# Ranking the edges of a graph beside a spectral tower: sizes, places and pacing of the ranking work

**Profiler page.** The page is one execution under the profiler, slowest core; times in us unless marked ns, Lnnn a source line. Parts: engine busy times, 40 slices in busy tenths (PEclk is TensorE's granted clock), DMA queues, the critical chain, the costliest instruction groups (busy, mean ns, idle before and its releaser), DMA issues. The chain is left out here.

```text
span 10946.3 us, 156350 instructions
## 1 busy us (share of the span) xinstructions
PE 8748.7 (80%) x62276; PEld 5333.8 (49%) x62276; DVE 7006.8 (64%) x9390; ACT 4467.7 (41%) x10421; POOL 5559.9 (51%) x5677
## 2 busy tenths in 40 slices
PE   4999899999999098748888888887667578888847
PEld 2666566666666066432222222223332467777742
DVE  5868778820000189943499999996354558777753
ACT  1333333333343033323377878774233323323212
POOL 0000777777777500017655555555437167777760
PEclk7999899989999599859999999998768589999967
DMA  5000100010010000010000000000000032222320
GB/s 187 21 20 22 34 22 23 22 36 22 21 32 23 9 20 22 4 39 1 1 2 2 2 2 2 2 2 1 1 1 1 13 46 57 58 53 53 61 54 8
DMA packets 273722, 274.66 MB, mean 25 GB/s; under 512 B 204823, under 2 KB 231135, under 8 KB 267170
## 3 DMA queue, kind: packets, MB, share of 16 engines
q1 hardware_dynamic: 91458, 242.92, 6.7%
q0 software_dynamic: 181536, 21.74, 3.5%
HBM read 203.28 MB, written 60.99 MB: 24 GB/s over the span
## 5 line engine op out<-in xcount | busy, mean ns | idle before, releaser
L2399 POOL DMA_INDIRECT sorted<-by_row_rows,by_row_idx x2112 | 2052.8, 972 | 2659.3 <-SPq L62 1121.4
L2485 POOL DMA_INDIRECT sorted<-r_rows,r_pos x2112 | 2052.5, 972 | 1707.0 <-PE bank L597 1064.3
L2065 DVE TENSOR_TENSOR a_top<-bank,a_k 128x2048 f32<-128x2048 f32 x896 | 1972.4, 2278 | 7.8 <-ACT a_qs L2120 6.9
L2780 PE MATMUL bank<-g_tab,g_hot 128*128 128x256 f32 x6336 | 1458.1, 394 | 298.4 <-issue 181.1
L2764 POOL DMA_INDIRECT g_g<-table,g_el x1320 | 1309.1, 992 | 402.3 <-issue 402.3
L2780 PEld LDWEIGHTS bank<-g_tab,g_hot 128*128 128x128 f32 x6336 | 1251.2, 198 | 505.1 <-issue 193.0
L578 PE MATMUL bank<-f_space,f_proj 128*128 128x512 f32 x2048 | 982.6, 603 | 379.0 <-DVE f_qa L780 376.7
L2267 PE MATMUL bank<-a_top,sc_pick_row 128*32 128x512 f32 x7168 | 950.6, 614 | 309.7 <-DVE a_top L2065 293.9
L2474 DVE TENSOR_TENSOR_SCAN r_work<-r_hit,r_base 128x528 f32<-128x528 bf16 x772 | 1017.2, 1318 | 27.6
L780 DVE TENSOR_TENSOR f_qa<-f_qa,bank 128x512 f32<-128x512 f32 x128 | 82.2, 683 | 1471.4 <-PE bank L587 1278.0
L2113 ACT ACTIVATE a_over<-a_k,a_qs 128x64 f32<-128x64 f32 x4096 | 1021.4, 337 | 0.0
(11 more groups left out here) (573 smaller groups left out, 12989.1 us busy)
## 6 DMA issues: line engine op xcount, KB each, us to landing
f_wm<-folded SPq DMA_DIRECT2D x16, 4608.0 KB
g_near<-near SPq DMA_DIRECT2D x198, 256.0 KB, 6.4
sorted<-r_rows,r_pos POOLq DMA_INDIRECT x2112
sorted<-by_row_rows,by_row_idx POOLq DMA_INDIRECT x2112, 2.1
states<-g_st SPq DMA_DIRECT2D x33, 768.0 KB, 4.0
g_g<-table,g_el POOLq DMA_INDIRECT x1320, 2.6
fp_raw<-t_modes SPq DMA_DIRECT2D x4, 2304.0 KB, 15.4
folded<-fp_turned SPq DMA_DIRECT2D x16, 576.0 KB, 9.1
```

The source lines that it names most:

```text
L2065: v.tensor_tensor(top[:, n % RD].rearrange("p q (h s) -> p q h s", s=S), q, kk, ALU.max).then_inc(top_done, 1)
L2399: p.indirect_dma_start(out=self.dst, out_offset=bass.IndirectOffsetOnAxis(ap=self.idx[:, k:k + 1], axis=0), in_=self.rows[:, k, :], in_off ...
L2485: p.indirect_dma_start(out=self.dst, out_offset=bass.IndirectOffsetOnAxis(ap=self.pos[:, k // PART_STEPS, at:at + 1], axis=0), in_=self.ro ...
L2780: last = pe.matmul(out, hot[:, n % HB, k, j * P:(j + 1) * P], by_near[:, k, :, 0:HD * EX], start=(k == 0), stop=(k == NEAR - 1))
```

**Starting point.**

- time, median of three: 10940.16 us
- span of the profiled execution: 10946.3 us
- PE busy: 8748.7 us, 80%
- DVE busy: 7006.8 us, 64%
- ACT busy: 4467.7 us, 41%
- POOL busy: 5559.9 us, 51%
- sends of the first pass, POOL (L2485): x2112, 2052.5 us busy
- scans of the ranks, DVE (L2474): x772, 1017.2 us busy

**Reference program.**

```python
h = fno(x, ...)                                  # _L0_tok_ref, 4 spectral layers, 128 images of 64x64
h = h + l0_attention(layernorm(h)); h = h + experts0(layernorm(h))
h = h + l1_attention(layernorm(h)); h = h + experts1(layernorm(h))
h = h + l2_attention(layernorm(h)); h = h + experts2(layernorm(h))
h = h + l3_attention(layernorm(h))
# last layer
src = concatenate([edge_index[0], loops]); dst = concatenate([edge_index[1], loops])   # 262144 edges and one loop per node
e = leaky_relu(a_src[src] + a_dst[dst])
alpha = exp(e - segment_max(e, dst)[dst]) / segment_sum(...)[dst]
agg = segment_sum(h[src] * alpha, dst)           # becomes the gate of the last experts
```

**Modification.** The first pass has five parts of 220, 352, 484, 528 and 528 columns instead of four of 528. How many items stand before each add is planned from an assumed free time of DVE in each chunk (slot_us) and an assumed cost of each item, instead of by fixed counts. 21 of the 128 first counts move to the prelude. The sends lose their waits on PE's progress and wait only for their part's positions and rows. The second pass loads its rows into two buffers and is planned in the same way from chunk 50 on; what the plan can't place before the tower's last add is split: 8 items after that add (TAIL_ITEMS), 14 in the stage that loads the tokens (TOKEN_ITEMS), and the rest (LATE_ITEMS), one third of an item per step, in the loop of the first expert layer. The positions stay in on-chip memory, so the first expert layer's fetch of them is gone. The diff, cut to its core:

```diff
+                early = iter(range(EARLY_COUNTS))
+
+                def count_some(n):
+                    for i in itertools.islice(early, n):
+                        ranks.count(v, c, i, COLS)
+
+                count_some(5)
...
+                    if l in (1, 2):
+                        count_some(8 if l == 1 else EARLY_COUNTS - 18)
...
-    send_at = lambda k: FIRST_SEND + 11 * k // 2
-    row_done_at = lambda part: next(n for n in range(ROW_CHUNK, UNITS * CHUNKS) if rank_items(n)[1] >= COLUMN_ITEMS + (2 + part) * ROW_BINS)
+    columns, by_rows = column_plan(), row_plan()
+    placed_at = [next(n for n in range(UNITS * CHUNKS) if columns[n + 1] >= COLUMN_FIRST + (part + 1) * P) for part in range(COLUMN_PARTS)]
+    row_done_at = [next(n for n in range(UNITS * CHUNKS) if by_rows[n + 1] >= ROW_FIRST + (part + 1) * ROW_BINS) for part in range(ROW_PARTS - 1)]
+    column_offset_at = next(n for n in range(UNITS * CHUNKS) if columns[n + 1] >= COLUMN_FIRST)
+    row_offset_at = next(n for n in range(UNITS * CHUNKS) if by_rows[n + 1] >= ROW_FIRST)
...
-                        done = PART_STEPS * (part - 1)
+                        done = COLUMN_CUTS[part - 1] // STEP_COLS
                         for j in range(HD_SENDS):
                             sp.wait_ge(sent[j], 16 * STEP_COLS * len(range(j, done, HD_SENDS)))
-                    sp.dma_start(ranks.rows[:, part % 2], ranks.edges[:, part * QC:(part + 1) * QC, :]).then_inc(rows_in[part % 2], 16)
+                    lo, hi = COLUMN_CUTS[part:part + 2]
+                    sp.dma_start(ranks.rows[:, part % 2, 0:hi - lo], ranks.edges[:, lo:hi, :]).then_inc(rows_in[part % 2], 16)
...
                 def nodes(part):
                     if part == 0:
                         sp.wait_ge(scattered, 1)
-                        sp.wait_ge(place_out, 16 * PARTS)
-                    else:
-                        sp.wait_ge(nodes_used, part)
-                    sp.dma_start(ranks.rows[:, 0], ranks.by_column[:, part * QC:(part + 1) * QC, :]).then_inc(nodes_in, 16)
+                        sp.wait_ge(place_out, 16 * COLUMN_PARTS)
+                    if part >= 2:
+                        sp.wait_ge(nodes_used, part - 1)
+                    lo, hi = ROW_CUTS[part:part + 2]
+                    sp.dma_start(ranks.rows[:, part % 2], ranks.by_column[:, lo:hi, :]).then_inc(rows_in[part % 2], 16)
...
-                for k in range(SEND_STEPS):
-                    p.wait_ge(placed, k // PART_STEPS + 1)
-                    p.wait_ge(rows_in[k // PART_STEPS % 2], 16 * (k // PART_STEPS // 2 + 1))
-                    p.wait_ge(y_done, send_at(k) + 1)
-                    ranks.send(p, k, 0, STEP_COLS // 2, sent[k % HD_SENDS])
-                    p.wait_ge(y_done, send_at(k) + 4)
-                    ranks.send(p, k, STEP_COLS // 2, STEP_COLS, sent[k % HD_SENDS])
+                for part in range(COLUMN_PARTS):
+                    lo, hi = COLUMN_CUTS[part:part + 2]
+                    p.wait_ge(placed, part + 1)
+                    p.wait_ge(rows_in[part % 2], 16 * (part // 2 + 1))
+                    for k in range(lo // STEP_COLS, hi // STEP_COLS):
+                        ranks.send(p, part, k * STEP_COLS, (k + 1) * STEP_COLS, sent[k % HD_SENDS])

...
+                def column_item(k):
+                    if k < P:
+                        ranks.count(v, c, k, COLS)
+                        if k == P - 1:
+                            v.sem_inc(counted, 1)
+                    elif k < COLUMN_FIRST:
+                        v.wait_ge(summed, 1)
+                        ranks.offsets(v, c, P, 0)
+                        v.sem_inc(based, 1)
+                    else:
+                        part, i = divmod(k - COLUMN_FIRST, P)
+                        lo, hi = COLUMN_CUTS[part:part + 2]
+                        ranks.rank(v, c, lo, hi, i)
+                        if i == P - 1:
+                            c.link(v.tensor_copy(ranks.pos[:, lo:hi], ranks.posf[:, 0:hi - lo]))
+                            v.sem_inc(placed, 1)
+
+                def row_item(k):
+                    if k < ROW_PARTS:
+                        lo, hi = ROW_CUTS[k:k + 2]
+                        v.wait_ge(rows_in[k % 2], 16 * (len(range(k % 2, COLUMN_PARTS, 2)) + k // 2 + 1))
+                        ranks.row_key(v, c, lo, hi, k % 2)
+                        v.sem_inc(nodes_used, 1)
+                    elif k < ROW_PARTS + ROW_BINS:
+                        i = k - ROW_PARTS
+                        ranks.count(v, c, i, COLS)
+                        if i == ROW_BINS - 1:
+                            v.sem_inc(counted, 1)
+                    elif k < ROW_FIRST:
+                        v.wait_ge(summed, 2)
+                        ranks.offsets(v, c, ROW_BINS, 1)
+                        v.sem_inc(based, 1)
+                    else:
+                        part, i = divmod(k - ROW_FIRST, ROW_BINS)
+                        lo, hi = ROW_CUTS[part:part + 2]
+                        ranks.rank(v, c, lo, hi, i)
+                        if i == ROW_BINS - 1:
+                            c.link(v.tensor_copy(ranks.pos[:, lo:hi], ranks.posf))
+                            v.sem_inc(row_placed, 1)
+
                 def rank_part(n):
-                    if n == ROW_CHUNK:
-                        for part in range(PARTS):
-                            v.wait_ge(nodes_in, 16 * (part + 1))
-                            ranks.row_key(v, c, part)
-                            v.sem_inc(nodes_used, 1)
-                    if n in (OFFSET_CHUNK, ROW_OFFSET):
-                        m, bins = (1, P) if n == OFFSET_CHUNK else (2, ROW_BINS)
-                        v.wait_ge(summed, m)
-                        ranks.offsets(v, c, bins, m - 1)
-                        v.sem_inc(based, 1)
-                    lo, hi = rank_items(n)
-                    for item in range(lo, hi):
-                        m, bins, done, j = (1, P, placed, item) if item < COLUMN_ITEMS else (2, ROW_BINS, row_placed, item - COLUMN_ITEMS)
-                        part, i = j // bins - 1, j % bins
-                        if part < 0:
-                            ranks.count(v, c, i)
-                            if i == bins - 1:
-                                v.sem_inc(counted, 1)
-                            continue
-                        ranks.rank(v, c, part, i)
-                        if i == bins - 1:
-                            c.link(v.tensor_copy(ranks.pos[:, part], ranks.posf))
-                            v.sem_inc(done, 1)
+                    for k in range(columns[n], columns[n + 1]):
+                        column_item(k)
+                    for k in range(by_rows[n], by_rows[n + 1]):
+                        row_item(k)
...
+                for k in range(by_rows[-1], by_rows[-1] + TAIL_ITEMS):
+                    row_item(k)
...
+                def late_rank(n):
+                    item, step = divmod(n - units, 3)
+                    i = ROW_BINS - LATE_ITEMS + item
+                    lo, hi = ROW_CUTS[ROW_PARTS - 1:]
+                    if item < 0 or item >= LATE_ITEMS:
+                        return
+                    if step == 0:
+                        late.run_up(v, c, hi - lo, i)
+                    elif step == 1:
+                        late.keep(v, c, hi - lo, i)
+                        if i == ROW_BINS - 1:
+                            c.link(v.tensor_copy(late.pos[:, lo:hi], late.posf))
+                            v.sem_inc(row_placed, 1)
+                    elif i + 1 < ROW_BINS:
+                        late.match(v, c, lo, hi, i + 1)
...
+                    if late is not None:
+                        late_rank(n)
...
+COLUMN_CUTS = (0, 220, 572, 1056, 1584, COLS)
+ROW_CUTS = (0, 528, 1056, 1584, COLS)
+COLUMN_PARTS, ROW_PARTS = len(COLUMN_CUTS) - 1, len(ROW_CUTS) - 1
+WIDEST = 528
 STEP_COLS = 44
-PART_STEPS = QC // STEP_COLS
-SEND_STEPS = PARTS * PART_STEPS
+SEND_STEPS = COLS // STEP_COLS
 ROW_BINS = NODES // P + 1
-COLUMN_ITEMS = (1 + PARTS) * P
-ROW_ITEMS = (1 + PARTS) * ROW_BINS
-OFFSET_CHUNK = 5
-FIRST_SEND = 12 * 8
+EARLY_COUNTS = 21
+COLUMN_FIRST = P + 1
+ROW_FIRST = ROW_PARTS + ROW_BINS + 1
 ROW_CHUNK = 50
-ROW_OFFSET = 53
-
-
-def rank_items(n):
-
-    first = (46, 22, 22, 22, 16)
-    if n < OFFSET_CHUNK:
-        return sum(first[:n]), sum(first[:n + 1])
-    per = (32, 16, 16, 16) if n < ROW_CHUNK else (40, 20, 20, 20)
-    start, origin, end = P, OFFSET_CHUNK, COLUMN_ITEMS
-    if n >= ROW_CHUNK:
-        start, origin, end = COLUMN_ITEMS, ROW_CHUNK, COLUMN_ITEMS + ROW_BINS
-    if n >= ROW_OFFSET:
-        start, origin, end = COLUMN_ITEMS + ROW_BINS, ROW_OFFSET, COLUMN_ITEMS + ROW_ITEMS
-    lo = start + sum(per[m % 4] for m in range(origin, n))
-    return min(lo, end), min(lo + per[n % 4], end)
+RELOAD_CHUNKS = (12, 24, 33)
+TAIL_ITEMS = 8
+TOKEN_ITEMS = 14
+
+
+def slot_us(n):
+
+    u, ch = divmod(n, CHUNKS)
+    if ch:
```

(106 more changed lines are left out.)

84 lines of the change are left out of this document (35 added, 49 removed).

**Outcome.** Faster: a run takes 3.8% less time than it did.

The changed kernel takes 10533.17 us (median of 4 runs, 10518.78 to 10535.12) beside 10942.5 us for the kernel before on the same chip: a ratio of 0.9624, interval 0.9612 to 0.9635, or 409 us less. The forecast was 10575 us with a range of 10510 to 10670.

The account below looks back on a forecast made before the run. PE was taken to bound the tower except where DVE's adds come late, mainly at chunk 50. The terms 275 + 90 + 12 - 10 - 4 sum to 363 us less, giving 10575 us, range 10510 to 10670.

Parts of the forecast that it names:

- The sends' pace: First pass: sends run 2695.2 us at POOL's own issue rate; their pacing holds nothing back, their end moves only with their start.
- The small first part: First pass: placed around chunk 6, near 700 us, so sends end near 3395 us and chunk 50's wait goes, removing 275 us.
- The slack of 90 us at chunk 50: Chunk 50: sends end near 3395 us, DVE arrives at about 3486 us, leaving about 90 us to spare.
- The second pass: From 3830 to 4700 us: DVE overfilled; fewer items per chunk remove most of PE's 70.6 and 31.2 us waits, say 90 us.
- Its sum of the gain: Whole kernel: 275 + 90 + 12 - 10 - 4 = 363 us, giving 10575 us.
- The clock: After the stall at chunk 50: PE's clock, 0.51 in the stall, need not climb back, gaining 10 to 15 us.
- nearly free: Tower's head and the load behind it: tail and token items cost almost nothing, as DVE is busy 2.11 of 60 us.
- charged 10 us: First expert layer: some forty items enter; DVE has room, but its operations lie in PE's round trips, costing 10 us.
- the two large terms: 275 us from chunk 50's wait going whole, and 90 us from fewer items per chunk in the second pass.
- the 12 us of clock: The sum's entry for PE's clock not having to climb back after the stall, forecast at 10 to 15 us.

**Why the prediction was right.**

The kernel fell from 10942.5 to 10533.17 us, and the main cause is one wait. Before the change VectorE (DVE) stood 278.6 us at chunk 50 of the tower's 64, until the edges that GpSimd (POOL) had scattered were back, and TensorE (PE) stood with it. By the starts of DVE's adds, which close each chunk, chunk 50 alone gives 289.3 us of the 444.5 us that the tower saves. The wait is gone because POOL's 2112 sends begin at 681.2 us instead of 1063.8. With the sends' old waits put back, they began at 1077.9 us, the wait at chunk 50 was there again, with 344.3 us, and the kernel took 10858.05 us.

**The sends' pace.** The prediction held that the old waits of the sends on PE's progress bound nothing but the start. Shown: with the same pace put back but begun at chunk 6, the kernel took 10537.16 us; with it begun at chunk 12 as before, the 10858.05 us above. The unpaced sends by themselves bring nothing; their start brings it all. How much of the start is the old mark's doing, the trace of the kernel before tells. There the first part's positions were ready at 995.8 us, and the first send went at 1063.8:

```profile
995.38 0.44 DVE L768 CAST r_pos<-r_work 128x528 int32<-128x528 f32 x1
```

So the mark held 68 us of the 382.6. Another 130 come from filling the chunks by plan and from the 21 counts in the prelude (with four equal parts the sends start at 865.5 us), and 184 from the small first part. No run takes out the plan or the early counts alone, and none lifts the mark in the kernel before.

**The small first part.** It was said to be placed near 700 us, and was at 681. The slack of 90 us at chunk 50 was too large a guess: the last send goes at 3406.6 us and DVE asks at about 3440, because the sends took 2725 us instead of 2695 and the tower itself had become 46 us faster up to there. With four equal parts the kernel took 10645.83 us, so the small part is worth 113 us. By that slack the first part could be placed some 30 us later at no cost at chunk 50, and placing it earlier would be worth nothing there; neither was run.

**The second pass.** Forecast at 90 us from PE's waits in the trace, measured 109.3 us. Of this, 87.8 us lie in the last four chunks, where the adds stood 53 us apart and now stand 35.7. The reason given, too many items in front of each add, was right; it is shown by a run for those four (with more items put back in front of them the adds came 50.4 to 51.0 us apart and 52 us were lost), and read from the adds alone for the nine before them.

**What the forecast missed.** Its sum of the gain was 363 us where 409 were measured. The missing term is in the first pass: chunks 12 to 15 and 28 to 30 belong to the last layer of an image group and are short for PE (35.7 us each behind the first), but 16 items, 32 before the first, held DVE for 42.7 us and more. There the changed kernel gains 38.6 and 23.6 us. The prediction took the first pass for PE's alone, on the ground that the large waits stood elsewhere. The trace of the kernel before showed these, from 1080 to 1260 us, and they were passed over; the one for ACT is 5.4 us after the change, and the one for the add is gone:

```profile
PE bank L633 <- ACT f_qa L721: 20.5, 1, 20.5
PE bank L578 <- DVE f_qa L780: 15.6, 3, 6.5
```

With equal slots in the short chunks put back, the kernel took 10620.24 us and its adds there came 50.2 us apart, which shows that term. Against it the front of the first pass loses 15.2 us by chunk 11: 8.2 of them go with the narrow parts, whose items of 220 columns cost 1.53 us where 1.32 were planned, and the other 7 stay with four equal parts too. The counts that went into the prelude delay the first add by 7.3 us; at the fourth 4.3 us are left.

**The clock.** 10 to 15 us were forecast for a clock that need not climb back after the stall. The trace of the kernel before answers it. The stall ends at 3829 us, and these are the rows around its end (stretch, length, PE, PEld, DVE, ACT, POOL busy, granted clock, DMA share, GB/s):

```profile
3820.00:3830.00 10.00, 0.00 (x0) 0.00 (x0) 9.86 (x10) 0.00 (x0) 0.00 (x0) 0.50 0.00 0
3830.00:3835.00 5.00, 4.58 (x13) 2.54 (x13) 4.96 (x5) 0.00 (x0) 0.00 (x0) 0.57 0.00 0
3835.00:3840.00 5.00, 5.00 (x25) 3.08 (x23) 4.90 (x6) 1.75 (x3) 0.00 (x0) 1.00 0.01 3
```

The granted clock is whole again some 5 us after the stall, so the term is about 2 us by this estimate (4.58 busy us at a granted clock of 0.57). A gain of the forecast size did come from faster matmuls, but in another place, and that is luck: over the stretches from chunk 11 to 16 and from 27 to 32 PE's busy time for the same work fell by 7.2 and 6.6 us, and the granted clock rose in the first from 0.87 to 0.90:

```profile
1007.00:1380.00 373.00, 310.99 (x3016) 202.83 (x3016) 291.01 (x469) 138.68 (x251) 241.49 (x246) 0.87 0.13 40
1022.00:1356.00 334.00, 303.82 (x3010) 201.09 (x3010) 298.92 (x505) 138.80 (x250) 258.71 (x247) 0.90 0.15 46
```

PE's short waits for the add stood there, 6.5 us at most, and the granted clock fell to 0.50 for 3 to 7 us at each. With the waits of 15.6 us and 15.1 of the 20.5, these 7.2 us make 37.9 of the 38.6.

**What it costs behind the tower.** The stage that loads the tokens was called nearly free; the 14 items in it are 36 us long and outlast the loads by about 9 us (58.5 us from the last add to the next attention with 10 items, 67.1 with 14, 58.7 before the change). The items in the first expert layer were charged 10 us; they cost 22.5, shown by moving 40 of the 41 elsewhere. About 8 us of it are in PE's chain, near what was charged. The other 14 come through an engine that the prediction left out: POOL's sends slow down beside the items, POOL ends the layer's stage, and the next stage starts that much later.

In sum: 289.3 at chunk 50, 109.3 behind it, 62.2 in the short chunks of the first pass, less 15.2 at its front and about 1 elsewhere, makes 444.5; less 8.5 in the token stage and 22 in the expert layer it is 414, and the profiled spans differ by 413.0 us. Beside the forecast, the mechanism of the two large terms was right and both were set 14 and 19 us too low, 47 us net of the first pass were missing, and 20 us more of cost behind the tower and the 12 us of clock, of which no more than 2 came, went the other way. That the total came within 46 us is in part such errors cancelling.

**What to carry to other kernels.**

When one engine does background work in front of hand-overs that another engine waits for, size it chunk by chunk to the shortest chunk's free time, not to the average: a whole pass can look bound by PE and still hold seven chunks in which it is not. A paced queue whose own rate is slower than its pace is set by its start alone; move the first item, and measure how much of the move lands before the next limit (here all but 30 us). Where work is moved into "free" time of an engine, look at who ends that stage: the price here came from the DMA-issuing engine, and moving 64 of its sends out of two expert layers into the attention between them, which had room, paid some 20 us.

**What the runs showed of the hardware that was not expected.**

POOL's indirect sends are slower beside DVE's ranking operations: 0.96 us each in quiet stretches, 1.17 to 1.90 us for many beside the items in the expert layer, 71 instead of 79 in 100 us. With the items gone from the layer, the stretches from 4660 us on show 78 or 79. The Trainium skill, in "SBUF — State Buffer", section "SBUF: two separate sides", describes a cause: a DVE operation in a two-port mode keeps GpSimd off the port pair that both share, so that it can't write the descriptors of its DMAs; the section names an operation with two inputs in SBUF as well, though only against GpSimd work that reads SBUF. The runs agree that there is a slowdown, and their traces separate the operations by what each send overlapped. Over the changed kernel and the runs that keep these items in the expert layer, of the three ranking operations 66 sends met the compare alone (one tensor read, 0.35 us) and took 0.95 to 0.97 us, as in quiet stretches. 29 met the copy under a mask alone (two tensors read, 0.74 us) and took 1.16 to 1.18 us. Those that met the scan alone (1.31 us) took 0.96 us for the most part and up to 1.62. So the compare is not what slows them; the other two can, depending on where in a send they fall: 43 sends that met the one-column copy and the copy under a mask behind it, but not the scan, took 0.95 to 0.96 us.

How much is lost depends on how the two rhythms fall together, not only on how busy DVE is. In the first pass of the changed kernel a send goes every 1.32 us beside items of 352 columns (205 in 271 us), 1.36 us beside those of 484 (253 in 345 us), 1.30 us beside those of 528 (601 in 779 us), and 1.26 us when the ranking is over (1053 in 1329 us). Against the kernel before, with all its items 528 wide (911 in 1180 us, then 1201 in 1516), that makes an estimated 28 us, which is nearly all of the 30 us by which the sends took longer.

A stage whose POOL sends end last is followed by a gap of about 14 us (14.3 us in the first expert layer after the change), where a stage that DVE ends is followed by one of 4.1 us. The code behind a stage resets the DMA state of the sends' semaphores on POOL (dma_reset), but the trace doesn't put the 14 us there: the resets and clears take about 3 us in both kinds of stage. The difference is the drain of POOL that stands before the barrier. It took 8.54 us after the 440 sends of the first expert layer, 9.20 after the 224 of the second and 5.93 after the 296 of the third, 5.27 after 400, 7.24 after 200 and 5.93 after 184 in the runs with other counts. It doesn't grow with the number of sends, and what sets it was not found.
